# Attention with a residual on eight cores: the bias row made at V tile 5, query/key weights with a wait of their own, x transposed through three buffers

### Which function is being tuned?

```python
q = x @ wq + bq                    # (n, 64)
k = x @ wk + bk                    # (n, 64)
v = x @ wv + bv                    # (n, 512)
attn = softmax(q @ k.T, axis=-1)   # (n, n)
out = (attn @ v) @ wo + bo + x
```

### Which lines change?

The bias row is made after V tile 5 in place of tile 11 (the product, the addition of bo on VectorE), so the eight additions of GpSimd can start from there; the projection of chunk 4, the next to write `max_ps`, waits for it. GpSimd's products for the bias row now wait until the four low parts of W are written. The copy of the query/key weights waits for their transfer alone; bkq has a semaphore of its own, waited on before the first `kq_high`. Chunks of transposed x pass through three buffers, `xt_in` and two stretches of `ring`, chunk 1 is loaded before bkq, and loads wait for the chunk three before. The small constants `ones_r` and `own_f` are written later in VectorE's order.

```diff
+    SLOTS = 3
-    BIAS_V = 11
+    BIAS_V = 5
...
+        def xt_src(c):
+            if c % SLOTS == 0:
+                return xt_in[:, :, :]
+            at = NT + (c % SLOTS - 1) * TPX
+            return ring[:, at:at + TPX, :].rearrange("p a (b n) -> p (a b) n", n=XC)
...
             def load_xT(c):
-                if c > 0:
-                    sp.wait_ge(s_xt_lo, 2 * c)
-                sp.dma_start(xt_in[:, :, :], xT_v[c]).then_inc(s_xt_in, 16)
+                if c >= SLOTS:
+                    sp.wait_ge(s_xt_lo, 2 * (c - SLOTS) + 2)
+                sp.dma_start(xt_src(c), xT_v[c]).then_inc(s_xt_in[c % SLOTS], 16)
...
             sp.dma_start(wkq_in, wkq.rearrange("(t p) r -> p t r", p=P)).then_inc(s_wkq_in, 16)
-            load_xT(0)
-            sp.dma_start(bkq[:, :], bkq_dram.rearrange("(r a) -> r a", a=1)).then_inc(s_wkq_in, 16)
+            for c in range(2):
+                load_xT(c)
+            sp.dma_start(bkq[:, :], bkq_dram.rearrange("(r a) -> r a", a=1)).then_inc(s_bkq_in, 16)
             sp.dma_start(bv_col[:, :], bv).then_inc(s_b_in, 16)
             sp.dma_start(bo_row[:, :], bo.rearrange("(a n) -> a n", a=1).to_broadcast([P, D])).then_inc(s_b_in, 16)
-            for c in range(1, 3):
-                load_xT(c)
+            load_xT(2)
...
             pool.wait_ge(s_b_in, 32)
+            pool.wait_ge(s_o_free, KT)
...
-            act.wait_ge(s_wkq_in, 32)
+            act.wait_ge(s_wkq_in, 16)
             nc.scalar.copy(wkq_hi[:, :, :], wkq_in).then_inc(s_wkq_hi, 1)
...
             for h in range(2):
                 x_high(1, h)
+            act.wait_ge(s_bkq_in, 16)
             kq_high(0)
...
             for h in range(2):
                 x_low(0, h)
-            dve.wait_ge(s_ident, 3)
-            nc.vector.tensor_scalar(ones_r[:, :], ident[:, 0:1], 0.0, 1.0, ALU.mult, ALU.add).then_inc(s_own, 1)
-            for r in (0, BK):
-                nc.vector.tensor_copy(own_f[r:r + BK, :], ident[r:r + BK, r:r + NB]).then_inc(s_own, 1)
             for t in range(KT):
                 dve.wait_ge(s_w_hi, t + 1)
                 nc.vector.tensor_tensor(w_lo[:, t, :], o_ps[t][:, :], read(w_hi[:, t, :]),
...
             kq_low(0)
+            dve.wait_ge(s_ident, 3)
+            nc.vector.tensor_scalar(ones_r[:, :], ident[:, 0:1], 0.0, 1.0, ALU.mult, ALU.add).then_inc(s_own, 1)
+            for r in (0, BK):
+                nc.vector.tensor_copy(own_f[r:r + BK, :], ident[r:r + BK, r:r + NB]).then_inc(s_own, 1)
...
+                if c == 4:
+                    pe.wait_ge(s_bias, 1)
                 hi, lo = xt_parts(c)
...
                 if t == BIAS_V:
-                    kq_ready(NX - 2)
+                    kq_ready(2)
```

More of the change, by code:

```diff
@@ L185, in attention_block @@
         s_wkq_in = sem("s_wkq_in")
-        s_xt_in = sem("s_xt_in")
+        s_bkq_in = sem("s_bkq_in")
+        s_xt_in = [sem(f"s_xt_in{i}") for i in range(SLOTS)]
         s_x_in = [sem(f"s_x_in{c}") for c in range(NU)]
@@ L375, in x_high @@
                 if h == 0:
-                    act.wait_ge(s_xt_in, 16 * c + 16)
+                    act.wait_ge(s_xt_in[c % SLOTS], 16 * (c // SLOTS) + 16)
                     if c >= 2 and c != NX - 2:
@@ L380, in x_high @@
                 ks = slice(h * KH, (h + 1) * KH)
-                nc.scalar.copy(xt_parts(c)[0][:, ks, :], xt_in[:, ks, :]).then_inc(s_xt_hi, 1)
+                nc.scalar.copy(xt_parts(c)[0][:, ks, :], xt_src(c)[:, ks, :]).then_inc(s_xt_hi, 1)
             def kq_high(c):
@@ L477, in x_low @@
                 hi, lo = xt_parts(c)
-                nc.vector.tensor_tensor(lo[:, ks, :], xt_in[:, ks, :], read(hi[:, ks, :]), ALU.subtract).then_inc(s_xt_lo, 1)
+                nc.vector.tensor_tensor(lo[:, ks, :], xt_src(c)[:, ks, :], read(hi[:, ks, :]), ALU.subtract).then_inc(s_xt_lo, 1)
             def kq_low(c):
```

### What did one profiled run look like?

How to read it: one execution, slowest core, us unless ns; L and a number is a source line. 1 busy time by engine, 2 the same in 40 slices (tenths; PEclk the granted TensorE clock), 3 DMA queues, 4 the chain that set the end, 5 groups by cost and what they waited for, 6 DMA issues and landing times.

```text
span 300.8 us, 3775 instructions; the slowest of 8 cores (294.8 to 300.8 us)
## 1 busy us (share of the span) xinstructions
PE 288.6 (96%) x1313; PEld 237.3 (79%) x1313; DVE 246.0 (82%) x399; ACT 142.9 (48%) x263; POOL 35.1 (12%) x30
## 2 busy tenths in 40 slices
PE   7959999999959999999999999999999999999994
PEld 6748888888847888878888887888888788888883
DVE  2578577759876999898999999999999999866754
ACT  3444665657405655534454653445475333444320
POOL 1074000000870000000008000001700000000000
PEclk9996999999978999999999999999999999999999
DMA  6804921221000000000250000024000002000005
GB/s 181 221 18 137 284 76 65 72 72 69 0 0 0 0 2 1 0 0 2 94 186 0 3 0 0 0 107 174 1 2 0 1 0 120 23 0 2 0 0 139
DMA packets 5154, 15.44 MB, mean 51 GB/s; under 512 B 784, under 2 KB 1808, under 8 KB 4240
## 3 DMA queue, kind: packets, MB, share of 16 engines
q1 hardware_dynamic: 5136, 15.21, 15.6%
HBM read 11.01 MB, written 4.19 MB: 51 GB/s over the span
## 4 chain that ended last, share of the span: by engine, by line
PE 75%; DVE 14%; issue 4%; DMA 3%; SPq 2%; ACT 1%; DVEq 0%
PE o_ps L768 16%; PE o_ps L774 15%; PE o_ps L769 15%; PE o_ps L693 5%; PE o_ps L694 4%; PE o_ps L695 4%; PE s_ps L743 4%; PE s_ps L742 4%; DVE key_max L508 3%; DMA bkq<-in_bkq_dram 3%; DVE key_sum L570 2%; DVE prob_lo L556 2%; DVE xt_lo L478 1%; PE max_ps L693 1%; PE max_ps L695 1%
## 5 line engine op out<-in xcount | busy, mean ns | idle before, releaser
L768 PE MATMUL o_ps<-v_hi,prob_hi 128*128 128x512 f32 (+1 forms) x172 | 66.5, 387 | 0.0
L769 PE MATMUL o_ps<-v_lo,prob_hi 128*128 128x512 f32 (+1 forms) x172 | 65.3, 383 | 0.0
L408 ACT ACTIVATE prob_hi<-prob 128x512 fp32r<-128x512 f32 x43 | 27.2, 633 | 61.9 <-PE o_ps L774 35.8
L774 PE MATMUL o_ps<-v_hi,prob_lo 128*128 128x512 f32 (+1 forms) x172 | 46.4, 383 | 0.0
L508 DVE TENSOR_TENSOR key_max<-ring,key_max 128x512 f32<-128x512 f32 x56 | 42.5, 759 | 2.6 <-DVE key_max L508 0.5
L351 POOL TENSOR_TENSOR xnat<-xnat,bias_row 128x512 f32<-128x512 f32 x16 | 25.3, 1612 | 164.8 <-DMA xnat<-in_x_dram 115.0
L556 DVE TENSOR_TENSOR prob_lo<-prob,prob_hi 128x512 fp32r<-128x512 f32 x43 | 31.7, 736 | 8.4 <-ACT prob L409 8.4
L768 PEld LDWEIGHTS o_ps<-v_hi,prob_hi 128*128 128x128 f32 x172 | 32.3, 188 | 7.0 <-issue 0.8
L400 ACT COPY ring<-s_ps 128x512 f32<-128x512 f32 x64 | 34.9, 580 | 5.3 <-PE s_ps L743 4.5
L769 PEld LDWEIGHTS o_ps<-v_lo,prob_hi 128*128 128x128 f32 x172 | 32.3, 188 | 6.1
L774 PEld LDWEIGHTS o_ps<-v_hi,prob_lo 128*128 128x128 f32 x172 | 31.7, 188 | 6.0
(11 more groups left out here) (133 smaller groups left out, 453.4 us busy)
## 6 DMA issues: line engine op xcount, KB each, us to landing
xt_in<-in_xT_dram SPq DMA_DIRECT2D x8, 512.0 KB, 4.0
xnat<-in_x_dram SPq DMA_DIRECT2D x4, 1024.0 KB, 6.0
out_dram<-xnat SPq DMA_DIRECT2D x3, 1024.0 KB, 4.2
ring<-in_wo_dram SPq DMA_DIRECT2D x4, 256.0 KB, 6.0
ring<-in_wvT_dram SPq DMA_DIRECT2D x3, 256.0 KB, 6.3
out_dram<-xnat SPq DMA_DIRECT2D x3, 256.0 KB, 3.3
ring<-in_wvT_dram SPq DMA_DIRECT2D x2, 128.0 KB, 2.9
prob<-in_wkq_dram SPq DMA_DIRECT2D x1, 256.0 KB, 8.1
```

What stands on the lines that cost most here:

```text
L408: nc.scalar.activation(prob_hi[i][:, :], prob[i][:, :], ACT.Exp).then_inc(s_prob_hi, 1)
L768: nc.tensor.matmul(ps[:, cols], hi, v_hi[:, m, cols], start=m == 0, stop=False)
L769: nc.tensor.matmul(ps[:, cols], hi, v_lo[:, m, cols], start=False, stop=False)
L774: mm = nc.tensor.matmul(ps[:, cols], lo, v_hi[:, m, cols], start=False, stop=m == NT - 1)
```

### How fast was the old version?

| | |
|---|---|
| time, median of 3 runs | 302.98 us (301.7 to 303.06) |
| profiled execution, its own time | 302.58 us |
| span of its slowest core (core 0) | 300.8 us |
| spans of the eight cores, 0 to 7 | 300.8, 300.0, 299.0, 299.0, 294.8, 299.4, 296.1, 299.6 us |
| granted TensorE clock of cores 0 to 7 | 0.977, 0.985, 0.988, 0.983, 0.999, 0.983, 0.999, 0.983 |
| TensorE busy on core 0 | 288.6 us (96%) |
| VectorE busy | 246.0 us (82%) |
| ScalarE busy | 142.9 us (48%) |
| GpSimd busy | 35.1 us (12%) |
| DMA | 15.44 MB, mean 51 GB/s |

### What was expected?

TensorE was taken to bound the kernel, 288.6 of 300.8 us. Gains of 5 + 5.5 = 10.5 us on core 0, other cores ending near or a little above 290, and 1.8 us outside the span gave 292.3 us, range 289.0 to 297.5.

### What happened to the run time?

New time over old: 0.9825, so faster.

| | before | after |
|---|---|---|
| time, median of 4 runs | 302.59 us (301.7 to 303.06) | 297.37 us (296.33 to 297.71) |
| profiled execution, its own time | 302.58 us | 296.33 us |
| span of its slowest core | 300.8 us (core 0) | 294.5 us (core 4) |
| spans of the eight cores | 294.8 to 300.8 us | 291.7 to 294.5 us |
| granted clock of the eight cores | 0.977 to 0.999 | 0.994 to 1.000 |

The ratio after to before is 0.9825, 95% interval 0.9804 to 0.9845: 1.75% or 5.2 us faster, half of what the prediction's sum had (10.5 us on core 0). Core 0 went from 300.8 to 294.4 us.

The account below looks back on a forecast made before the run.

Parts of the forecast that it names:

- the prediction's sum: Core 0: 5 us from the start of the kernel plus 5.5 us before the max gather, 10.5 us.
- Both gains that it counted: 5 us at the kernel's start and 5.5 us before the max gather, both on core 0.
- the opening: Kernel start, core 0: 3 us of idle and 3 of clock back, less 1 for chunk 1's slowed xt_lo pair.
- the gather's wait: Before the max gather, core 0: GpSimd's adds slow key_max; 3 us of idle and 2.5 of clock back.
- the bias row's own work on VectorE: VectorE before the max gather: moving the bias work frees another 0.7 to 1.1 us.
- Moving the adds to V tiles 6 to 9: VectorE chain before the max gather: GpSimd's eight adds moved away from it free some 3 us.
- The rival that it named: V tiles 6 to 9: adds slow splits, 3 us idle, 3.4 clock; gather wait stays; about 305 us; slower given 0.03.
- The end of core 4: Core 4, starting at 294.8 us, gains only about 1.5 + 3 us and ends near 290.
- GpSimd would start later: Kernel start: GpSimd starts later, with the split x ready before TensorE ends the weight product at 18.7 us.
- The weight copy's wait of 4.06 us: Kernel start: the weight copy waits 4.06 us for the bkq transfer, which only shares its semaphore.
- a slowed split of chunk 1: Kernel start: GpSimd now slows chunk 1's xt_lo pair, 1 us taken off the gain.

### Why was the prediction half right?

**Both gains that it counted came.** It took the opening to be TensorE's idle time plus a stretch at half clock, caused by a wait for a transfer that wasn't needed yet and by GpSimd slowing the split of chunk 0, and put its worth at 5 us on the slowest core. Core 0 started chunk 2's projection at 36.3 us before and at 31.1 after, 5.3 us earlier; the median of the eight cores gained 4.0 us (35.2 to 31.2). With the opening's part of the change alone the kernel took 0.9853 of the time before (interval 0.9791 to 0.9915), 4.4 us of 301.89. It took the gather's wait (3.07 us) to come from GpSimd's adds doubling VectorE's key_max chain. After, the wait is 0.18 us on every core and nothing of the 1.7 or 3.4 us of clock that six cores lost behind it; in the kernel with the opening's part alone it was 3.05 to 3.07 us with the clock lost again. Three rows account for it: two pairs of key_max and a short copy took 2.93 us less, and the wait fell by 2.89. The prediction also set down 0.7 to 1.1 us for the bias row's own work on VectorE; the row's addition had idle time behind it, so it gave nothing.

**The step that failed is the one that moved the adds for free.** "Moving the adds to V tiles 6 to 9 frees some 3 us of this VectorE chain" is true, but the sum put what the same twelve microseconds of GpSimd do in their new place at nothing. There they cover the split of chunk 5, by which VectorE makes its low part (xt_lo) for TensorE: two key_max took 3.00 in place of 1.49 us, the two xt_lo after them 2.73 in place of 1.28, together 2.96 us more, and TensorE stood 2.63 us before chunk 5's projection on all eight cores, with 1.7 us of clock lost behind it on four of them, the slowest among them. 2.63 + 1.7 = 4.3 us; the forecast of 292.3 missed the measured 297.37 us by 5.1, and the other 0.8 us is not accounted for. With the first eight adds narrowed to one column, and all else kept, the wait and the lost clock went and the kernel took 293.59 us (292.19 to 294.32). That is the main cause of the outcome: the opening's 4 to 5 us are kept, and the gather's wait and clock are largely traded for a wait and clock at chunk 5.

**That the time lies inside the stated range is luck.** The range ended at 297.5 us, 0.13 above the measured median, and two of the four runs took more (297.55 and 297.71). The sum had no term for a stall at chunk 5, and the prediction does not work out the upper end of its range.

**The rival that it named was this very stall.** As the way to 305 us the prediction had named that the adds slow the VectorE splits that feed TensorE, which then idles 3 us and loses 3.4 more at half clock. The idle time was nearly right (2.63 us) and the clock half of it (1.7 us); the end was wrong because the rival also let the other gains lapse, as if the cases excluded each other. The stall and the gains came together. A rival whose mechanism shows in rows ought to have a term in the sum. The price could be read before: key_max and split took 1.49 and 1.28 us, and TensorE began on the split 0.23 us after its end, so twice the time of both is an estimate of 2.5 us of wait.

**The end of core 4 missed for the same reason.** The prediction let core 4, which had kept its clock, gain 1.5 us in the opening and 3 at the gather and end near 290 us. Both gains came; it went from 294.8 to 294.5 us: 2.0 us earlier at chunk 2 and 2.9 us less wait at the gather, against 2.63 us of wait and 1.7 us of clock at chunk 5.

**Inside the opening, not every part did what it seemed to.** The prediction said that GpSimd would start later, which was right, but the wait for the low parts of W that the change adds isn't what holds it. With that wait taken out GpSimd still started at 20.1 to 23.5 us, when the bo row had landed, and chunk 0's split took 1.29 us on all cores: it is held by the landing of the bo row, which the change issues behind two chunks of x in place of one. The weight copy's wait of 4.06 us, which the prediction gave to the bkq transfer, was only in part that: with its own semaphore the copy still waited 1.1 to 3.8 us over the cores, for the weights themselves. Splitting off the semaphore alone, in the kernel before, let the split of chunk 0 run earlier but still beside GpSimd, at 2.14 us, and brought TensorE to chunk 2 at 32.6 us (median of the cores) against 35.2 before and 31.2 after. No run parts what brings the rest. The 1 us that the prediction took off for a slowed split of chunk 1 wasn't needed there: the split took 1.28 us on four cores and 2.13 on the others, and TensorE waited for it on none. What GpSimd's later products slowed instead was chunk 2's split, for which TensorE waited 0.3 to 0.9 us on four cores.

**What stays open:** the worth of the bias row's new place alone. The kernel before with that part alone took 302.08 us (301.15 to 303.21) beside a single comparable run of before at 301.95; from this and from the overlap of the intervals it is small, and no run shows its size.

### What carries over to other kernels?

When work moves off one engine's critical stretch, look up in the trace what it will stand beside in its new place, and give that neighbour's slowdown a term in the sum beside the gain. Here the doubled pairs (1.49 to 3.00 us and 1.28 to 2.73 us) had to be read at the next operation that TensorE waits for, less the slack there (0.23 us before). A semaphore shared by two transfers makes the first consumer pay for the last to land. Idle time is not the whole price of a wait when the clock falls behind it: 1.7 us came on top of 2.63 us at chunk 5, and 1.7 or 3.4 us on top of 3.05 to 3.08 us at the gather before.

### What did the runs show of the hardware?

Which VectorE operations GpSimd slowed went, for the large ones, with where their inputs lie. With GpSimd's adds beside them, key_max and xt_lo, both inputs in SBUF, took about twice their time, while v_lo, which reads one input from PSUM, took 0.69 us with and without (at 55.70 us in the change, at 54.52 us without the adds). The Trainium skill, page "SBUF — State Buffer", section "Who interferes with whom", says so: a VectorE instruction with two SBUF inputs contends with a GpSimd instruction that reads SBUF, and one with at most one such input, outside the two-port modes, does not. The trace agrees on these operations. A transpose and a reduction of a single SBUF input, 0.71 and 0.69 us, were not slowed by the adds either. But a short copy with a single SBUF input, block_top of 128x16, took 0.88 us beside them and 0.17 without, so a single input does not keep every operation clear of GpSimd; no run shows in which mode that copy ran.

The same idle time did not give the same clock. At chunk 5 the wait was 2.62 to 2.64 us on every core, and the clock fell behind it on four of eight cores in the change, on seven of eight in the kernel before with only the bias row moved, on six of eight in the change without GpSimd's wait for the low parts of W. At the gather the kernel before waited 3.05 to 3.08 us on every core: three lost 3.4 us, three 1.7, two nothing. Shorter waits can be followed by it too: in the opening of the kernel before, the clock fell within 1 us behind waits of 2.00, 1.98 and 1.84 us on cores 1, 3 and 5, while in the kernel before with only bkq's semaphore split off all eight cores waited 1.6 to 2.0 us at chunk 1 and none lost clock. So the price of the clock behind such a wait varies from core to core. The metric is the slowest core, and in the profiled execution after, the three longest spans (294.4, 294.5 and 294.5 us) were all of cores that paid it.
